# Four rounds of a twelve-layer kernel: a loop on the engines against rounds written out

### What does this kernel compute?

```python
# x: (16, 64, 128)   ctx_1024: (16, 1601, 128)
x = x + L0_xattn(layernorm(x), ctx_1024, ...)      # 16 heads, differential
x = x + L0_attn(layernorm(x), ...)
x = x + L0_ffn(layernorm(x), ...)                  # 4 experts, top 2
x = x + L1_xattn(ctx_1024, layernorm(x), mask0, ...)
x = x + L1_attn(layernorm(x), ...)                 # recurrence
x = x + L1_ffn(layernorm(x), ...)                  # 8 experts
x = x + L2_xattn(layernorm(x), ctx_1024, ...)
x = x + L2_attn(layernorm(x), ...)
x = x + L2_ffn(layernorm(x), ...)                  # 8 experts
x = x + L3_xattn(layernorm(x), ctx_1024, mask1, ...)
x = x + L3_attn(layernorm(x), ...)                 # top 32 keys
x = x + L3_ffn(layernorm(x), ...)                  # 4-bit weights and a low-rank term
return x
```

### What does the change do?

The loop over the rounds runs while the program is built, so that the program holds four copies of the body. Two state buffers outside the arena change roles each round: one is computed on and stored, the other is loaded for the round to come. The copy of the state is gone. Semaphores are cleared only once, after the preparation; the counts go on from round to round. The end of a round waits for the next round's loads; the stores of a round are waited for before the buffer is loaded again, and at the end of the last round. The last round issues no loads for a round to come. `ARENA` shrinks, and the first experts' weights start at another place in the arena.

```diff
-        self.x = sb("x_state", [P, 2 * P])
+        self.states = [sb(f"x_state{i}", [P, 2 * P]) for i in range(2)]
+        self.x_next, self.x = self.states
...
-        self.x_next = self.at(X_NEXT, 2 * P)
...
-ARENA = 16640
-X_NEXT = 16000
+ARENA = 16384
 AWAY = 8192
-EXPERTS0 = 10496
+EXPERTS0 = 10240
...
-            pe.wait_ge(M.count(loaded).sem, 16)
+            pe.wait_ge(M.count(loaded).sem, M.count(loaded).at(16))
...
+    M.count(loaded).passed(16)
...
 def load_pair(sp, M, i, A):
-    loaded = M.count("pair_loaded")
+    loaded, stored = M.count("pair_loaded"), M.count("pair_stored")
+    if i >= 2:
+        sp.wait_ge(stored.sem, stored.at(0))
...
-def take_latents(nc, M):
-
-    with nc.Block(no_gpsimd_drain=True) as block:
-        @block.vector
-        def _(dve):
-            dve.tensor_copy(M.x[:, :], M.x_next)
+def turn_over(M):
+
+    M.x, M.x_next = M.x_next, M.x
...
-def store_pairs(nc, M, i, out):
+def store_pairs(nc, M, i, out, last):
...
-            sp.wait_ge(stored.sem, stored.at(32))
-            sp.wait_ge(loaded.sem, loaded.at(16 * PAIR_LOADS))
+            if last:
+                sp.wait_ge(stored.sem, stored.at(32))
+            else:
+                sp.wait_ge(loaded.sem, loaded.at(16 * PAIR_LOADS))
     stored.passed(32)
-    loaded.passed(16 * PAIR_LOADS)
+    if not last:
+        loaded.passed(16 * PAIR_LOADS)
...
-                                         load=lambda sp: load_pair(sp, M, i + 1, A)),
+                                         load=lambda sp: load_pair(sp, M, i + 1, A) if i + 1 < rounds else None),
...
-        with nc.Fori(0, out.shape[0] // 2) as i:
-            take_latents(nc, M)
-            for n, layer in enumerate(layers[:upto]):
+        for i in range(rounds):
+            turn_over(M)
+            for layer in layers[:upto]:
                 layer(i)
-            store_pairs(nc, M, i, out)
-            restart(nc, M)
+            store_pairs(nc, M, i, out, i + 1 == rounds)
```

More of the change, by code:

```diff
@@ L1212 @@
 TK_MASK = TK_TOPS + 128
-assert TK_MASK + 96 <= X_NEXT
+assert TK_MASK + 96 <= ARENA
 def self_attention_top(nc, M, n, *, scale, top, load):
@@ L2760, in load_second @@
             second.passed(96)
+        rounds = out.shape[0] // 2
         ahead = RowsAhead(M)
```

### What does the profiler show before the change?

One profiled execution on the slowest core, in us unless ns is written; L12 is line 12 of the kernel. 1 busy time (PEld: TensorE's weight loads), 2 busy tenths in 40 slices (PEclk: granted clock), 3 DMA queues, 4 the chain that ended last, 5 costly groups with the idle time before them and its releaser, 6 DMA issues. The chain is left out here.

```text
span 4320.0 us, 67080 instructions
## 1 busy us (share of the span) xinstructions
PE 3461.5 (80%) x24892; PEld 2505.0 (58%) x24892; DVE 2726.2 (63%) x6665; ACT 2155.1 (50%) x4170; POOL 1134.7 (26%) x697
## 2 busy tenths in 40 slices
PE   3777897899577798789867779879976777987996
PEld 2445565677344465677634545567754454566774
DVE  2887653476788664357678766435767877633675
ACT  2874652343486464244457646324436855632442
POOL 1653530000264452000036355100004625510000
PEclk9997998899699899899979889989988988998997
DMA  6540012010353002000144300300015420020001
GB/s 221 78 58 34 18 49 70 9 31 21 62 67 70 12 20 102 15 16 24 33 62 61 66 20 12 117 1 24 16 33 73 71 44 20 20 109 1 24 16 34
DMA packets 107542, 197.89 MB, mean 46 GB/s; under 512 B 9378, under 2 KB 83532, under 8 KB 105292
## 3 DMA queue, kind: packets, MB, share of 16 engines
q1 hardware_dynamic: 107212, 193.46, 19.8%
HBM read 140.44 MB, written 0.52 MB: 33 GB/s over the span
## 5 line engine op out<-in xcount | busy, mean ns | idle before, releaser
L211 POOL TENSOR_TENSOR stat<-stat,weights 128x2 f32<-128x2 f32 x48 | 33.5, 698 | 2119.8 <-DVE stat L201 2023.5
L782 POOL TENSOR_TENSOR arena<-arena 128x1601 f32<-128x1601 f32 x124 | 445.7, 3594 | 339.1 <-DVE arena L831 339.1
L818 DVE TENSOR_SCALAR_CACHE_REDUCE arena<-scores_banks 128x1024 f32<-128x1024 f32 (+1 forms) x512 | 486.2, 987 | 45.4 <-PE scores_banks L593 44.7
L712 ACT ACTIVATE arena<-arena,small 128x1601 f32<-128x1601 f32 x256 | 418.6, 1635 | 130.2 <-DVE small L821 128.7
L2029 POOL TENSOR_TENSOR row_numbers<-row_numbers,weights 128x8 f32<-128x8 f32 (+1 forms) x224 | 377.3, 1685 | 368.0 <-DVE row_numbers L2077 364.9
L298 PE MATMUL bank_d<-arena,ctx_rows 128*128 128x128 f32 (+3 forms) x3536 | 423.0, 277 | 2.1 <-DVE weights L2493 2.1
L298 PEld LDWEIGHTS bank_d<-arena,ctx_rows 128*128 128x128 f32 (+1 forms) x3536 | 405.3, 192 | 2.9 <-DVE weights L2493 2.9
L593 PE MATMUL scores_banks<-arena,weights 128*128 128x512 bf16 (+1 forms) x1024 | 252.8, 345 | 111.9 <-DVE arena L818 90.0
L2076 DVE TENSOR_REDUCE row_numbers<-weights 128x8 f32<-128x512 f32 (+1 forms) x224 | 153.0, 683 | 198.8 <-ACT weights L1957 139.4
L314 ACT ACTIVATE arena<-arena,small 128x1601 f32<-128x1601 f32 x136 | 222.5, 1636 | 86.0 <-DVE small L349 85.7
L1886 PE MATMUL bank_d<-arena,weights 128*128 128x128 f32 (+2 forms) x1792 | 225.5, 280 | 13.8 <-DVE small L2127 6.7
(11 more groups left out here) (502 smaller groups left out, 8137.5 us busy)
## 6 DMA issues: line engine op xcount, KB each, us to landing
arena<-weights SPq DMA_DIRECT2D x256, 150.1 KB, 4.5
weights<-in_weights SPq DMA_DIRECT2D x8, 4096.0 KB, 12.1
ctx_cols<-in_ctxT SPq DMA_DIRECT2D x34, 800.5 KB, 5.6
ctx_rows<-in_ctx SPq DMA_DIRECT2D x34, 768.0 KB
arena<-weights SPq DMA_DIRECT2D x128, 100.1 KB, 4.6
arena<-in_experts SPq DMA_DIRECT2D x4, 3072.0 KB, 10.0
weights<-in_weights SPq DMA_DIRECT2D x1, 11791.0 KB, 42.9
arena<-in_ctxT SPq DMA_DIRECT2D x8, 800.5 KB
```

The costliest lines, as they stand in the source:

```text
L712: act.activation(buf(u, s), buf(u, s), ACT.Exp, bias=negmax_col(u, s), accum_out=first_total(u) if s == 0 else second_total(u)).then_inc(p ...
L782: pool.tensor_tensor(buf(u, 0), buf(u, 0), buf(u, 1), ALU.add).then_inc(weights.sem, 1)
L818: dve.tensor_scalar(buf(u, s)[:, a:e], M.psS[:, a:e], 1.0, None, ALU.mult, ALU.max, accum_out=max_col(u, s, p)).then_inc(used.sem, 1)
```

### How fast was the old version?

| what | value |
|---|---|
| time, median of 3 runs | 4322.62 us (4320.95 to 4323.15) |
| profiled execution: its own time | 4321.74 us |
| profiled execution: its span | 4320.0 us |
| instructions | 67080 |
| TensorE matmul busy | 3461.5 us (80%) |
| VectorE busy | 2726.2 us (63%) |
| ScalarE busy | 2155.1 us (50%) |
| GpSimd busy | 1134.7 us (26%) |
| mean granted TensorE clock | 0.908 of full speed |
| first work of rounds 1, 2 and 4 (first statistics on the state) | 74.65, 1139.30, 3262.42 us |

### Did it help?

New time over old: 0.9959, so close to no change.

| | before | after |
|---|---|---|
| time, median | 4322.27 us (4320.95 to 4323.15, 6 runs) | 4304.65 us (4304.08 to 4305.94, 6 runs) |
| span of the profiled execution | 4320.0 us | 4304.2 us |
| instructions | 67080 | 66577 |
| mean granted TensorE clock | 0.908 | 0.908 |

The ratio is 0.9959 with a 95% interval of 0.9948 to 0.9969: 17.6 us less, a clear gain, and inside the forecast range of 4291 to 4309 us.

A forecast was written before the change was run, and what follows sets the result against it. Bound by one serial control chain at three round handovers, every engine idle: 25.5 us of gaps less 3 x 1.8 gives 20, plus 0.7 and about 1 at the ends; 4322.6 - 21.7, about 4301 us, range 4291 to 4309.

The forecast's parts named there:

- The gap that stays: Between rounds, each gap keeps two stores' issue (0.48 us ahead, 0.91 long) and a block's end (0.4): 1.8 us.
- The ends: Before the first round its copy goes, 0.7 us; after the last stores the last clearing and loop end, about 1 us.
- The rival, instruction fetch: Fetching a program four times as long starves engines, 10 us a round, 4340 us; given little chance (slower: 0.03).
- inside a round nothing moves ... give nothing back or little: Inside rounds only buffer addresses shift; TensorE's low-clock stretch at a round's head stays, giving back nothing or little.
- The last round drops a load that nobody needs: In the last round a load is dropped; counted under nothing moving inside a round, with no size of its own.

### Why was the prediction right, and what it missed?

**The main cause, shown.** The kernel ran 17.6 us faster because a serial chain in which every engine stood still, three times in the program between two rounds, shrank from 8.6 to 1.73 us each: 20.56 us in all, by the trace of the profiled execution. Undoing parts of it gives the links, for the three gaps together: the loop's jump is 11.90 us (the old kernel with only its loop written out), the wait for the stores' landing 3.42 us (put back alone into the new one), and the clearing of the semaphores with its barrier, together with the copy of the state and its block, 5.24 us (what is left between those two, not split further). Per gap that is 3.97, 1.14 and 1.75 us. With the whole gap put back in the new program, by VectorE operations that change nothing, all but 4.3 us of the gain went: 4320.15 us against 4324.46 for the old kernel on the same chip, and that difference is within the noise (ratio 0.9984 to 1.0003).

**The gap that stays.** I had said 1.8 us: 0.48 to the store's issue, 0.91 of issuing, 0.4 for the end of a block. Measured 1.73, but by other parts: 0.33 to the issue, 0.84 of issuing and 0.56 from there to the first statistics. That the sum came out within 0.1 us is in part luck, as two parts were too large and one too small. Still, a gap's remainder can be estimated from the trace of the kernel before when every step that stays has a row in it. The gaps of before together were 25.75 us, where I had said 25.5.

**The ends.** Said: 0.7 us for the first round's copy, 1 us behind the last store. Measured: from the end of preparation to the first statistics 0.97 us instead of 1.72, so 0.75, though the preparation itself ended 0.3 us later in that execution; and 1.5 us less behind the last layer norm, 1.34 of it from the last issue of a store to the span's end. With the gaps, 22.5 us came off outside the rounds in the profiled execution, against 21.7 forecast.

**The rival, instruction fetch.** I had set aside that a program four times as long would be starved (at 10 us a round, a price that came from no row), since the instruction queues already moved 4.4 MB for 67080 instructions. They moved 4.24 MB for 66577 afterwards, and the new program with the old gap put back had rounds that sum to 4186.4 us against 4187.0: no cost of straight code shows. Fetching may matter on the loop's side: of the six instruction packets that the old kernel moved inside its first gap none was left there when the loop alone was written out, and over the whole execution the larger instruction queue moved 201 packets instead of 210, three fewer for each jump. The Trainium skill, "Advanced Engine Details and Errata", section ISA Cache, gives lines of 16 KB and only two of them; the trace agrees on the size for the larger instruction queue, where one packet is 3.44 MB / 210 = 16.4 KB, while those of the other are half as large (0.98 MB / 120 = 8.2 KB). By the section Control Flow Timing of the same page of the Trainium skill a compare-and-branch is about 108 ns; the jump measured here is 3.97 us, so a branch of that price is not what costs. That the engines wait for these fetches is an inference, not shown. It rests on their time in the gap and on their absence without the jump; no run changed the fetch by itself.

**The step that failed** is the term "inside a round nothing moves ... give nothing back or little". It was set at zero and measured 6.7 us in the profiled execution, 4.4 in a second profile of the same kernel: the four rounds sum to 4193.7 and 4191.4 us against 4187.0. I had looked at the clock only around the gap. There it was 0.50 in the last 7 us of a round and in the gap, before the change and after, and over the first 5 us of rounds 2 to 4 it was 0.62 to 0.65 before and 0.50 to 0.71 after. The loss lies hundreds of microseconds further on: in one stretch of round 3, the eighth layer, the same 212 matmuls took 22.04 us of TensorE instead of 19.09, at a granted clock of 0.57 instead of 0.64, and the stretch 32.63 us instead of 29.62; ScalarE and VectorE were busy as long as before. This is no property of the new code: with the old gap put back the same stretch was back at 29.62 us, and so it was in the new kernel started 1.9 us later. With only the loop of the old kernel written out it was the eighth layer of round 1 that took 32.62 us, and that of round 3 took 29.62. The Trainium skill, "TensorE: Matmul & The Clock Gate", Part 1, says that the gate's clockwork "doesn't reset when your kernel starts"; the traces agree in that one code gets different clocks in different executions, and that two rounds of one kernel differed by 3.1 and 0.8 us between two executions (the other two by 0.04 us or less). So, by the medians, about 5 us of the 22.5 never reached the time, and the middle of the forecast, 4301 us, was 3.6 us too low. What gives the clock its places was not found: the time from the program's start does not order the long and the short cases.

**A term in the same step that hid part of this.** "The last round drops a load that nobody needs" was put at nothing too. The eleventh layer of the last round, which had issued these loads, took 50.68 us instead of 52.48, at a granted clock of 0.60 in both, and 50.66 to 50.69 us in all five profiles without the loads, against 52.48 to 53.20 in the three with them. That is a gain of about 1.8 us. No run put these loads back alone, so the cause is argued, but the repetition leaves little room. With this set aside, the rest of the rounds grew by 8.5 us in the profiled execution, not 6.7.

**What stays open.** TensorE's busy time in the four rounds grew by 5.3 us of the 6.7 that the rounds grew by; for the rest no clock or wait was traced. The rounds of the three profiled executions with the 8.6 us gap (gap put back, old kernel, old kernel started later) sum to 4186.4, 4187.0 and 4189.8 us; those with a shorter one to 4190.0, 4191.4, 4193.7, 4196.3 and 4196.4. A shorter gap went with longer rounds each time, though by as little as 0.2 us, with one profile for each kernel but the new one, and on more than one chip. Whether that is only placing (the three long ones share nearly the same period from round to round) or an effect of TensorE's shorter rest was not separated: the kernel that put the gap back restored both the rest and the period. With the loop alone written out the rounds of the profiled execution were 9.4 us longer where the gaps gave 11.9, and the time fell by only 4.8 us, so one part of such a change measured alone can mislead.

### What carries over to other kernels?

A point where all engines meet behind a jump, a semaphore clearing or a store's landing was worth its full length here, once for each time it was passed: read it as the time from the last write of the old round to the first read of the new one, and subtract what must stay. Count the gain by adding the links from the trace, then hold back a few microseconds (here 4 to 9 in 4300) for TensorE's clock, whose low stretches did not stay on the same instructions from kernel to kernel here. When a small change moves the time less or more than its links say, compare the same stretches of the two traces with their granted clock before looking for a cause in the code.

### What did the runs show of the hardware that was not expected?

- A jump back to the head of a loop whose body runs for over 1000 us cost 3.97 us on average with all engines idle, more than the wait for the landing of two 64 KB stores (1.14 us) and the clearing of the semaphores with its barrier (about 1.0 us of SyncE's wait) together.
- The kernel with the gap put back spread over 4317.62 to 4325.46 us in 10 runs and its mean clock from 0.905 to 0.908, the faster runs mostly at the higher clock. The old kernel beside it on that chip did the same (4320.65 to 4327.78 us, 0.904 to 0.908); in the two other measurements the old kernel spread over 2.2 and 3.9 us, and the changed kernel's 6 runs over 1.9 us.
- Starting the changed kernel's rounds 1.9 us later made it no slower: 4303.51 us (4 runs) against 4304.65 and 4303.94, these two measured apart from it.
